# A gated graph network: chunks 2 and 3 of the last step as a pair of gates, and the reset state inside gate h's products

## What was changed

In gate h of every pair the blocks of r * state are now operands of the seven products themselves: VectorE forms the four sums t1, t2, t3 and t4 of them, ScalarE and VectorE split them (t1 and t2 in one operation of 1024 columns), and each product has nine matmuls; `pair_state` is gone. Chunks 2 and 3 of the last step are a pair like the others, so groups 2 and 3 of that step make all seven outputs too. The heads of both chunks follow the gates, chunk 3 first, and ScalarE in place of VectorE makes the high half of the hidden rows. The layer norms of chunks 0 and 1 are taken together while gate r of the last pair runs, and ScalarE scales their rows. The first group of steps 2 to 4 opens with the products P1, P5 and P3 (banks a, e, c), with P6 (bank b) after them; the first pair gate of step 1 opens with t3. The diff, cut to its core:

```diff
--- before.py
+++ after.py
+RS_ORDER = ("y11", "y22", "t12", "t3", "y21", "t4")
+
+HEAD_ORDER = (0, 1, 3, 2)
...
-        def paired(t, g):
-            return g < 2 or t < LAST
+
+        def headed(t, g):
+            return t == LAST and g >= 2
+
 
         def y_order(t, g):
...
-            return ("y22", "t3", "y11", "t1", "t2", "y21", "t4") if paired(t, g) else ("y22", "y12", "y11", "y21")
+            return "y22", "t3", "y11", "t1", "t2", "y21", "t4"
...
+        def rs_before(n):
+            t, c = n // CH, n % CH
+            if t == 0:
+                return FT * n
+            pairs = 2 * (t - 1) + (1 if c >= 2 else 0)
+            return FT * CH + len(RS_ORDER) * pairs
+
...
+            def pair_reset_hi(t, p, name):
+                n, sums = pair_at(t, p), 4 * pair_index(t, p)
+                if name in ("y11", "y22", "y21"):
+                    tile = {"y11": 0, "y22": 2, "y21": 3}[name]
+                    act.wait_ge(s_rs, FT * n + tile + 1)
+                    src, dst = r_pair[:, tile, :], rs_at(t, p, name)[:, 0, :]
+                elif name == "t12":
+                    act.wait_ge(s_rt, sums + 3)
+                    src, dst = rs_sums_12, rs_sums_at(t, p)[0][:, :, 0, :]
+                elif name == "t3":
+                    act.wait_ge(s_rt, sums + 2)
+                    src, dst = sum_v, rs_at(t, p, "t3")[:, 0, :]
+                else:
+                    act.wait_ge(s_rt, sums + 4)
+                    src, dst = r_pair[:, 1, :], rs_at(t, p, "t4")[:, 0, :]
+                nc.scalar.activation(dst, src, ACT.Identity, scale=SIGX).then_inc(s_rsh, 1)
 
             def pair_gates(t, p):
                 pair_seed(t, p, 1, 0)
+                if t == LAST and p == 1:
+                    act.wait_ge(s_rstd, 1)
+                    normalize_act(0, range(JC))
+                    normalize_act(1, range(JC))
                 pair_base_21(t, p, 0)
                 for s in range(1, 4):
                     pair_seed(t, p, 1, s)
-                for i in range(3):
+                pair_act(t, p, 0, 0)
+                pair_reset_hi(t, p, "y11")
+                for i in range(1, 4):
                     pair_act(t, p, 0, i)
-                    pair_reset_hi(t, p, i)
-                pair_act(t, p, 0, 3)
                 pair_copy(t, p, 1)
-                pair_reset_hi(t, p, 3)
+                pair_reset_hi(t, p, "y22")
+                pair_reset_hi(t, p, "t12")
+                pair_reset_hi(t, p, "t3")
+                pair_reset_hi(t, p, "y21")
                 pair_seed(t, p, 2, 0)
+                pair_reset_hi(t, p, "t4")
...
+                if t == LAST and p == 1:
+                    pair_act(t, p, 2, 2)
+                    last_hi(2, 0)
+                    last_hi(2, 1)
+                    pair_act(t, p, 2, 3)
+                    last_hi(3, 0)
+                    last_hi(3, 1)
+                    return
...
+                    final_hi(0)
+                    final_hi(1)
+                group(t, 2)
+                state_hi(t, 1)
+                group(t, 3)
+                pair_gates(t, 1)
+            head_act(2)
+            head_act(3)
+
+
+            for i, q, js in ((0, 2, range(JC)), (1, 3, range(JC // 2, JC))):
+                part = slice(HEAD_ORDER[q] % 2 * JC, (HEAD_ORDER[q] % 2 + 1) * JC)
+                act.wait_ge(s_var, i + 1)
+                nc.scalar.activation(ln_t[:, 5, part], ln_t[:, 0, part], ACT.Sqrt).then_inc(s_root, 1)
+                act.wait_ge(s_rstd, i + 2)
+                normalize_act(q, js)
 
 
...
+            def pair_reset_sum(t, p, name):
+                n, first = pair_at(t, p), 4 * pair_index(t, p)
+                b11, b12, b22, b21 = [r_pair[:, i, :] for i in range(4)]
+                if name == "t1":
+                    dve.wait_ge(s_rs, FT * n + 2)
+                    nc.vector.tensor_tensor(sum_1, b12, b11, ALU.subtract).then_inc(s_rt, 1)
+                elif name == "t3":
+                    dve.wait_ge(s_rs, FT * n + 3)
+                    nc.vector.tensor_tensor(sum_v, b22, b12, ALU.subtract).then_inc(s_rt, 1)
+                elif name == "t2":
+                    dve.wait_ge(s_rt, first + 1)
+                    nc.vector.tensor_tensor(sum_u, b22, sum_1, ALU.subtract).then_inc(s_rt, 1)
+                else:
+                    dve.wait_ge(s_rs, FT * n + 4)
+                    dve.wait_ge(s_rt, first + 3)
+                    nc.vector.tensor_tensor(b12, b21, sum_u, ALU.subtract).then_inc(s_rt, 1)
+
+            def pair_reset_lo(t, p, name):
+                dve.wait_ge(s_rsh, rs_before(pair_at(t, p)) + RS_ORDER.index(name) + 1)
+                if name == "t12":
+                    t12 = rs_sums_at(t, p)[0]
+                    src, hi, lo = rs_sums_12, t12[:, :, 0, :], t12[:, :, 1, :]
+                else:
+                    src = {"y11": r_pair[:, 0, :], "y22": r_pair[:, 2, :], "y21": r_pair[:, 3, :],
+                           "t3": sum_v, "t4": r_pair[:, 1, :]}[name]
+                    hi, lo = rs_at(t, p, name)[:, 0, :], rs_at(t, p, name)[:, 1, :]
+                nc.vector.scalar_tensor_tensor(lo, src, SIGX, hi, ALU.mult, ALU.subtract).then_inc(s_rsl, 1)
 
...
             def pair_gates(t, p):
+                if t == LAST and p == 1:
+                    first_roots()
                 pair_sum_u(t, p, 0)
                 y_lo(t, 2 * p + 1, "t4")
                 pair_sum_12(t, p, 0)
                 pair_sum_22(t, p, 0)
                 for s in range(4):
                     pair_degree(t, p, 1, s)
-                for i in range(3):
-                    pair_reset(t, p, i)
-                    pair_reset_lo(t, p, i)
+                pair_reset(t, p, 0)
+                pair_reset_lo(t, p, "y11")
+                pair_reset(t, p, 1)
+                pair_reset_sum(t, p, "t1")
+                pair_reset(t, p, 2)
+                pair_reset_sum(t, p, "t3")
+                pair_reset_sum(t, p, "t2")
                 pair_reset(t, p, 3)
                 pair_sum_u(t, p, 1)
-                pair_reset_lo(t, p, 3)
                 pair_sum_12(t, p, 1)
+                pair_reset_lo(t, p, "y22")
+                pair_reset_sum(t, p, "t4")
+                pair_sum_22(t, p, 1)
+                pair_reset_lo(t, p, "t12")
                 pair_degree(t, p, 2, 0)
-                pair_sum_22(t, p, 1)
-                for s in range(1, 4):
-                    pair_degree(t, p, 2, s)
-                for i in range(4):
-                    pair_keep(t, p, i)
+                pair_reset_lo(t, p, "t3")
+                pair_degree(t, p, 2, 1)
+                pair_reset_lo(t, p, "y21")
+                pair_degree(t, p, 2, 2)
+                pair_reset_lo(t, p, "t4")
+                pair_degree(t, p, 2, 3)
+                pair_keep(t, p, 0)
                 pair_sum_u(t, p, 2)
+                pair_keep(t, p, 1)
                 pair_sum_12(t, p, 2)
+                pair_keep(t, p, 2)
                 pair_sum_22(t, p, 2)
+                pair_keep(t, p, 3)
                 pair_update(t, p, 0)
                 pair_update(t, p, 1)
+                if t == LAST and p == 1:
+                    last_lo(2, 0)
+                    pair_update(t, p, 2)
+                    last_lo(2, 1)
+                    pair_update(t, p, 3)
+                    last_lo(3, 0)
+                    last_lo(3, 1)
+                    return
                 if p == 1:
                     rows_lo(CH * t + 2, 0)
                     row_sums(CH * t + 2)
...
-            statistics(2, 0)
-            statistics(2, 1)
-            head_split(CH - 1)
-            statistics(2, 2)
-            ln_link(statistics(2, 3))
-            aggregate(range(JC))
-            variance(0)
-            add_rows(CH - 1, range(JC // 2))
-            inverse_root_by_act(0)
-            add_rows(CH - 1, range(JC // 2, JC))
+                    final_lo(0)
+                    final_lo(1)
+                    nc.vector.tensor_tensor(degd_late, deg[:, :, cols(3)], deg[:, :, cols(2)], ALU.subtract) \
+                        .then_inc(s_gdeg, 1)
+                group(t, 2)
+                state_sums(t, 1)
+                state_lo(t, 1)
+                group(t, 3)
+                pair_gates(t, 1)
+            head_lo(2, 0)
+            head_lo(2, 1)
+            add_rows(2, range(JC // 2))
+            head_lo(3, 0)
+            add_rows(2, range(JC // 2, JC))
+            head_lo(3, 1)
             for j in range(JC):
-                last = statistics(CH - 1, j)
+                last = statistics(2, j)
             ln_link(last)
             aggregate(range(JC, 2 * JC))
-            variance(1)
-            inverse_root_by_act(1)
-            normalize(CH - 1, JC, range(JC // 2))
+            variance(2)
+            add_rows(3, range(JC // 2))
+            inverse_root_by_act(2)
+            add_rows(3, range(JC // 2, JC))
+            for j in range(JC):
+                last = statistics(3, j)
+            ln_link(last)
```

(143 more changed lines are left out.)

391 lines of the change are left out of this document (167 added, 224 removed).

## The program it belongs to

```python
state = prop_state                         # x, 2048 x 256
for _ in range(5):
    s_in  = state @ in_W.T + in_b
    s_out = state @ out_W.T + out_b
    a_in, a_out = Af @ s_in, Af.T @ s_out  # Af: 2048 x 2048, 0 or 1
    a = concatenate([a_in, a_out, state], axis=-1)
    r = sigmoid(a @ r_W.T + r_b)
    z = sigmoid(a @ z_W.T + z_b)
    joined = concatenate([a_in, a_out, r * state], axis=-1)
    h_hat = tanh(joined @ h_W.T + h_b)
    state = (1.0 - z) * state + z * h_hat
out = tanh(state @ o1_W.T + o1_b) @ o2_W.T + o2_b
result = layernorm(x + out)                # along the 256 features
```

## Where the time went without the edit

| | |
|---|---|
| time, median of 3 runs | 989.48 us (988.64 to 991.54) |
| the profiled execution: its own time, its span | 987.27 us, 985.5 us |
| granted TensorE clock, mean | 0.997 |
| PE, busy | 965.1 us (98%), 4480 matmuls |
| DVE, busy | 735.6 us (75%) |
| ACT, busy | 457.0 us (46%) |
| POOL, busy | 35.8 us (4%) |
| share of PE in the chain that ended last | 91% |

### Its profile

The page is one execution under the profiler, slowest core; times in us unless marked ns, Lnnn a source line. Parts: engine busy times, 40 slices in busy tenths (PEclk is TensorE's granted clock), DMA queues, the critical chain, the costliest instruction groups (busy, mean ns, idle before and its releaser), DMA issues.

```text
span 985.5 us, 11893 instructions
## 1 busy us (share of the span) xinstructions
PE 965.1 (98%) x4480; PEld 441.2 (45%) x4480; DVE 735.6 (75%) x1157; ACT 457.0 (46%) x640; POOL 35.8 (4%) x43
## 2 busy tenths in 40 slices
PE   7999999999999999999999999999999999999995
PEld 3444444444444444444444444444444444445443
DVE  4999999888876688767668775876676687645756
ACT  4667665553354246433534552463345335412443
POOL 0311100000000000000000000000000100001100
PEclk9999999999999999999999999999999999999998
DMA  9999993324810454383035617601570681032101
GB/s 342 393 416 370 395 328 102 81 60 109 224 52 1 131 152 93 59 206 110 1 86 151 137 20 166 184 5 43 150 172 12 146 221 55 1 112 81 44 1 43
DMA packets 199784, 134.34 MB, mean 136 GB/s; under 512 B 62256, under 2 KB 191920, under 8 KB 195760
## 3 DMA queue, kind: packets, MB, share of 16 engines
q1 hardware_dynamic: 197424, 125.20, 44.1%
q0 software_dynamic: 2304, 8.39, 2.2%
HBM read 102.11 MB, written 16.78 MB: 121 GB/s over the span
## 4 chain that ended last, share of the span: by engine, by line
PE 91%; DVE 5%; ACT 2%; issue 1%; DMA 0%; ACTq 0%; SPq 0%; DVEq 0%
PE bank L1792 35%; PE bank L1932 19%; PE bank L1911 12%; PE bank L1717 11%; PE bank L1924 6%; PE bank L1943 4%; PE bank L1711 1%; PE bank L2003 1%; PE bank L2024 1%; ACT areg L739 1%; DVE pq_words L1354 0%; DVE pq_words L1347 0%; DVE pq_words L1341 0%; DMA pq_words<-in_gate_w 0%; DVE pq_words L1108 0%
## 5 line engine op out<-in xcount | busy, mean ns | idle before, releaser
L1792 PE MATMUL bank<-areg,xop_words 128*128 128x512 fp8e4 x1792 | 389.4, 379 | 0.8 <-DVE pq_words L1354 0.8
L1792 PEld LDWEIGHTS bank<-areg,xop_words 128*128 128x128 f16 x1792 | 174.9, 98 | 212.9 <-DVE pq_words L1354 2.7
L739 ACT ACTIVATE areg<-pq_words 128x512 f16<-128x512 f32 x90 | 56.3, 629 | 163.8 <-DVE pq_words L1354 62.7
L1932 PE MATMUL bank<-areg,pq_words 128*128 128x512 f16 x504 | 119.2, 379 | 0.7 <-DVE areg L1390 0.7
L1717 PE MATMUL bank<-areg,xop_words 128*128 128x512 fp8e4 x512 | 111.5, 379 | 1.8 <-ACT areg L555 1.8
L1932 PE MATMUL bank<-areg,w 128*128 128x512 f16 x378 | 90.9, 379 | 1.4 <-DVE areg L1390 1.4
L1390 DVE SCALAR_TENSOR_TENSOR areg<-pq_words,areg 128x512 f16<-128x512 f32 x90 | 62.2, 691 | 32.4 <-ACT areg L739 30.6
L1717 PEld LDWEIGHTS bank<-areg,xop_words 128*128 128x128 f16 x512 | 50.0, 98 | 62.4 <-issue 2.2
L1932 PEld LDWEIGHTS bank<-areg,pq_words 128*128 128x128 f16 x504 | 49.3, 98 | 60.4 <-DVE areg L1390 1.2
L565 ACT ACTIVATE areg<-tmp 128x2048 fp8e4<-128x2048 int32 x31 | 59.2, 1909 | 31.1 <-DMA tmp<-in_adj_t 17.2
L1911 PE MATMUL bank<-pq_words,w 128*128 128x512 f16 x288 | 65.4, 379 | 0.0
(11 more groups left out here) (214 smaller groups left out, 1208.3 us busy)
## 6 DMA issues: line engine op xcount, KB each, us to landing
areg<-kept_operands SPq DMA_DIRECT2D x112, 512.0 KB, 4.3
tmp<-in_adj_t SPq DMA_DIRECT2D x16, 1024.0 KB, 8.0
tmp<-in_adj SPq DMA_DIRECT2D x15, 1024.0 KB, 7.0
kept_operands<-xop_words POOLq DMA_DIRECT2D x11, 512.0 KB, 8.1
kept_operands<-areg SPq DMA_DIRECT2D x4, 1024.0 KB, 10.4
areg<-in_x SPq DMA_DIRECT2D x7, 512.0 KB, 6.1
kept_operands<-tmp POOLq DMA_DIRECT2D x5, 512.0 KB, 3.2
pq_words<-in_gate_w SPq DMA_DIRECT2D x6, 384.0 KB, 5.4
```

The lines of the kernel that those rows point to most:

```text
L739: nc.scalar.activation(y_dst(t, g, name)[:, 0, :], src, ACT.Copy, scale=PSC).then_inc(s_yh, 1)
L1792: last = nc.tensor.matmul(dst[:, :], xop[:, m // 2, operand_block(xo, part, m % 2), :], place8[:, mo, m, :], start=first and m == pairs[0] ...
L1932: last = nc.tensor.matmul(dst[:, :], weights(d, wp), yop[:, d, Y_PLACE[name], xp, :], start=False, stop=final and d == 1 and (wp, xp) == P ...
```

## On the chip

New time over old: 0.9973, so close to no change.

The changed kernel takes 986.59 us (median of 14 runs, 985.13 to 988.45); the kernel before, in 14 runs beside it, 988.81 us (987.92 to 992.01). The ratio is 0.9973 with a 95% interval of 0.9961 to 0.9985: 1.5 to 3.9 us faster.

A forecast was written before the change was run, and what follows sets the result against it. TensorE was taken to bound the kernel, its matmuls 0.216 us apart. Matmuls 10.4 + opening 1 - tail 5.7 - step boundaries 1 gave about 4.7 us saved: 984.8 us, range 981.5 to 989.0.

The forecast's parts named there:

- the outcome held to be likeliest: Whole kernel: faster by over 0.3%, chance 0.68; within 0.3% had 0.24 and slower 0.08.
- The matmuls: Gates: seven pairs save 21 matmuls, chunks 2 and 3 of the last step 27; together 48, 10.4 us.
- Opening step 1's first pair with the product t3: Start of step 1's first pair gate: opening with t3 may save about 1 us more.
- The head that leaves the gates: Last step: chunk 2's head moves from inside chunk 3's gates to behind them; hidden products 2.6 us a chunk in the tail.
- As long as the other engines keep up: TensorE's gates: condition under which each matmul removed saves 0.216 us.
- where one step passes to the next: Step boundaries: updates come some 2 us later, split rows land close to when needed; 1 us allowed in all.
- The feared delay of every pair by VectorE's added sums: Every pair: VectorE holds up TensorE by over 1 us; with the clock falling in the tail, 993 us; slower had 0.08.
- The tail: After the last gate product: both heads follow the gates, 18.8 us becomes about 24.5, 5.7 us given back.
- The last output products: Tail: stepped chain of both heads starts them about 12.7 us after the gates, against 7.1 before.

## Looking back

### Why the prediction was right, and which step of its sum was not

The prediction was 984.8 us in a range of 981.5 to 989.0, 4.7 us saved: 48 matmuls less, against a longer tail. Measured were 986.59 us, 2.2 us under the kernel before, a ratio of 0.9973 (0.9961 to 0.9985). The direction and the range were right. The saving is less than half of the forecast, and the outcome held to be likeliest, faster by over 0.3%, was just missed at 0.27%. That the time lies within the range is in part luck: 7.8 us of loss had no term in the sum, and four terms that were too pessimistic by 5.2 us together made up for most of it.

**The main cause of the outcome.** The reset state (r * state) as an operand of gate h's products, with the new opening of step 1's first pair, saves about 6.3 us, and making chunks 2 and 3 of the last step a pair of gates gives about 4 of them back. With the first part alone, those chunks left as twelve single gate tiles, the kernel took 982.99 us, 0.994 (0.9925 to 0.9954) of before; with both it took 986.59, 0.9973 (0.9961 to 0.9985). The pair of the last step has 27 matmuls less (5.8 us), and the 12 matmuls of a head's hidden layer (2.6 us) have left its stretch. Yet from its first gate matmul to its last TensorE takes 48.6 us, after 49.2. Its matmuls alone would take 40.8; 7.8 us were lost in three waits and at a lower clock. The tail, which is what follows the last gate product, grew by 4.9 us, from 19.0 (18.97) to 23.8 (23.83).

**The matmuls (right).** 48 fewer at 0.216 us were to give 10.4 us. TensorE has 4432 in place of 4480. The stretch from a pair's first gate matmul to the next group went from 41.44 to 40.79 us (817.11 to 858.55, then 812.08 to 852.87, for the first pair of the last step), which is three matmuls. The six pairs between step 1's first and the last step's second all show this.

**Opening step 1's first pair with the product t3 (right, too small).** The forecast was about 1 us. Two waits of 2.1 us together became one of 0.3, which is 1.8.

**The head that leaves the gates (left out of the sum).** A head is the output network of one chunk. Before, the hidden products of chunk 2's head stood inside the gates, ahead of the mark from which the tail was counted. The forecast put them into the new tail and did not take them out of the stretch before it: 12 matmuls, 2.6 us too pessimistic.

**"As long as the other engines keep up" (the step that failed).** The sum allowed 1 us where one step passes to the next and nothing inside the pairs. Those passages cost at most 0.15 us each (48.70 to 48.85 us from there to the next gates, in both kernels). The feared delay of every pair by VectorE's added sums did not come: the seven other pairs ran without a new wait. The last pair lost 7.8 us, and the experiments name the causes in turn:
- 3.1 us of idle time at the second product of gate r, and 1.7 us because the granted clock was 0.53 for nine matmuls after it. The additions that finish chunk 1's output rows, and the seeds and degree terms that prepare gate r's banks, stood behind eight sums and halves in VectorE's queue. With them moved up, this wait and its slow matmuls went, and the kernel took 982.90 us.
- 1.3 us behind eight row scalings of the layer norm, which ScalarE does in one piece of 4.0 us in gate r. Once the first wait was gone this one was 2.4 us, and the clock fell behind it in its turn. With the scalings moved into ScalarE's idle time as well, the pair took 41.0 us, with no wait in it.
- 1.3 us at gate z, because GpSimd's additions on the x rows made VectorE's sums take 1.2 us in place of 0.69. With the load of those rows held back, 0.2 us were left.

The idle times and the slow matmuls are 7.3 us. The other 0.5 is the passage of the last matmul through the array, 0.16 us at each of the three waits.

**The tail (right in sum, two parts off).** The forecast was 24.5 us, measured were 23.8. The last output products were to start 12.7 us after the gates and started after 10.8 (971.12). What follows their start was put at 11.8 us and took 13.0. The 11.8 is about what lies between 973.75 and the end in the kernel before; but 973.75 is the start of VectorE's last low half, and the output products started at 973.53, 12.0 us before the end. In the changed kernel VectorE has four statistics of chunk 2 (1.40 us) to take there, where it had two (0.74) before.

With these terms the sum is 10.4 + 2.6 + 1.8 - 7.8 - 4.9 = 2.1 us, against 2.2 between the medians. The spans of the two profiled executions differ by 1.4 only, because the changed kernel's also lost 0.6 us before step 1 and 0.2 where steps meet. Against the 4.7 us of the forecast, 2.6 (the head), 0.8 (the opening), 0.8 (the tail) and 1.0 (the passages) came out better and 7.8 worse.

How to keep the pair of the last step with neither its waits nor the longer tail was not tried. The best kernel here, with the additions early and the scalings late, took 981.50 us, and its tail grew by another 2.3 us where GpSimd's additions met the last updates of the state. It is not shown to beat the kernel that leaves this pair out: 982.99 us, with intervals of 0.9911 to 0.9947 and 0.9925 to 0.9954 of before, which overlap.

### What to carry to other kernels

Where TensorE is the bound, a matmul saved was worth its 0.216 us only where the other engines' queues had the next operands ready in time. In seven pairs no new wait came and the gain was whole; in the one new pair 7.8 us were lost to three pieces of side work that stood in the wrong place. Before forecasting, walk each engine's queue through the one stage that is new, and look for work that is ready long before its turn (additions ready at 901.4 and done from 913.0) or that runs in one long piece (4.0 us of scalings). Removing the first wait alone let the next one grow from 1.3 to 2.4 us and moved the fall of the clock to it, so look at the whole stretch again after each repair. When a tail is compared, use the same mark in both kernels and count what crossed it.

### What the runs showed of the hardware

GpSimd's additions on SBUF rows (128x256, two inputs) slow VectorE's instructions with both inputs in SBUF: sums of 128x512 from 0.69 us to between 1.18 and 1.21, and low halves by scalar_tensor_tensor from 0.74 to 1.21. The sums that read a PSUM bank stayed at 0.68 beside them, and so did, at 0.69, the sum of two SBUF inputs that started in the same moment as the first addition (935.13). The Trainium skill, SBUF — State Buffer, section "Who interferes with whom", says that a tensor_tensor with both inputs in SBUF contends with GpSimd's reads; the trace agrees, 1.2 us against 0.69.

The granted clock fell after idle gaps of TensorE of 3.07 us (0.53 over the next nine matmuls) and of 2.44 us; in the second case the first three matmuls after the gap still ran at full rate (0.66 us) and the nine after them took 3.63 us, at a clock of 0.54. It stayed at 1.00 after single gaps of 1.30 and 1.26 us, and through gaps of 1.33, 1.48 and 1.48 us with six matmuls between them. The Trainium skill, Advanced Engine Details and Errata, section "Clock Domains", notes that the array's clock is gated to 1.2 GHz when idle; the 0.53 after the gap of 3.07 us agrees. After these two gaps the lower clock cost 1.7 us on top of the gap. With the x rows loaded late the same gap of 3.07 us stood there, and nine matmuls behind it took 3.33 us, 1.4 more than at full rate.
